# A batch-norm and triple attention kernel on one core: squares two tiles at a time, a reordered image end and statistics, and another split of the last image's additions

## The chip, the cores and the metric

The kernel runs on one core of a Trainium2 chip. The metric is the device time of one execution in microseconds (us). The core has five engines that run their own instruction streams and meet at semaphores: TensorE (PE), VectorE (DVE), ScalarE (ACT), GpSimd (POOL) and SyncE (SP), which here issues most of the DMAs.

## The reference

The input x is 16 images of 256 channels by 128 rows by 128 columns in float32 (268 MB).

```python
mean, var = x.mean((0, 2, 3)), x.var((0, 2, 3))              # for each channel, over the whole input
x_norm = (x - mean) * rsqrt(var + EPS) * bn_w + bn_b
gate(z) = sigmoid(conv7x7([max over axis 1, mean over axis 1] of z) + b)
o1 = gate over (C, W), pooled over H     # times x_norm
o2 = gate over (H, C), pooled over W     # times x_norm
o3 = gate over (H, W), pooled over C     # times x_norm
out = x + gamma * (o1 + o2 + o3) / 3
```

So x is needed twice: once for the statistics of all channels, and once for the result.

## The kernel before

An image is cut into 16 tiles of 8 rows; a tile has two halves of 128 channels, so a half tile (a "unit", 32 to an image) is 128 partitions by 1024 pixels. One whole image (`image`, 16 MB) lies in SBUF.

**Sweep 1** (16 images, a hardware loop on each engine) reads x once. For each tile:

- ScalarE squares each half with a running sum (`squares`, for the variance), 32 instructions an image (L594). The squared values themselves go to a junk tile.
- VectorE keeps the maximum over rows in PSUM (L781, L785), and sums the folded columns to `wsum` (L797, written to the tile `wmax`). At the image's end it reduces the maxima to `hmax_raw` (L805).
- GpSimd folds the columns of 11 of the 16 tiles in two or three additions (L497, L500, L504). A fold may start when VectorE has used the fold before the last (`fold_used`); the first of an image needs all folds of the image before.
- TensorE adds the rows up by transposing them onto `conv_ps` (L920), and for the five tiles of `GROUP` it transposes pixels onto `turn_ps`, which ScalarE copies out in three instructions (`COPIES`, L600).
- SP reloads a tile for the next image once all four have used it (`squared`, `max_step`, `fold_ready` or `w_grouped`, `h_summed`; L321 to L328).

At the end of an image a chain of small steps makes three pools for each channel: TensorE multiplies the five grouped copies by a row mask onto `csum_ps` (L941, waits for `grouped_out`), adds the transposed `wsum` (then `w_turned`) and the transposed `hmax` (then `pools_turned`); ScalarE copies `conv_ps` (L610) and `csum_ps` (L611) to `pools` (then `pools_out`) and sends them to HBM. VectorE must not write `wsum` of the next image before `w_turned`, and TensorE must not write `conv_ps` of the next image before `pools_out`. GpSimd adds each image's row sums to a total (`add_h`, L430).

**Between the sweeps** TensorE sums the total (L985), VectorE works out scale A and shift D of each channel, and their thirds A3 and D3, in 17 tiny dependent steps (L827 to L847), with a square root on ScalarE after the sixth (L625). ScalarE starts to normalise (L638) and TensorE to turn A and D into rows (L992) after step 17.

**Sweep 2** pools the normalised image 26 units ahead of the unit that is gated and stored. For each unit ScalarE makes the normalised and the scaled value (L638, L694), TensorE builds the three gates' sum in PSUM (L1135), VectorE multiplies (L886), GpSimd adds x (L549), SP stores and reloads. The gate over (H, W) goes through HBM (`via_s`) and comes back as rows of `pix`, 16 pixel rows (four units) a group, two buffers; SP issues these small loads in its stream of stores, at the steps in `S_ROWS`. In the last image nothing is left to pool, and VectorE takes six of the 32 additions (`DVE_ADDS`: units 9, 13, ..., 29; L904).

## Time and profile before

| | us |
|---|---|
| median of 3 runs | 2568.39 |
| the three runs | 2570.0, 2568.39, 2559.68 |
| the profiled execution | 2558.82 |
| its span in the profile | 2557.1 |

| engine | busy us | share |
|---|---|---|
| VectorE | 2415.5 | 94% |
| GpSimd | 2242.4 | 88% |
| ScalarE | 2094.3 | 82% |
| TensorE | 1981.3 | 77% |

In the profile, times of rows are microseconds from the span's start. "Idle before" is the time in which the engine did nothing ahead of an instruction, and the arrow names what ended it. Sweep 1 lasts until about 797 us, sweep 2 from about 804 us to the end.

### The profile page before, as it was taken

The numbers are of one execution on the slowest core, as the hardware profiler recorded it, in microseconds if no ns is written. First come the engines' busy times: TensorE is split into PE (matmuls) and PEld (weight loads), VectorE is DVE, ScalarE is ACT, GpSimd is POOL, SyncE is SP. The second block draws the span as 40 slices with busy tenths as digits, with TensorE's granted clock in tenths as the row PEclk, the third lists the DMA queues.
The fourth block names the chain that finished last, engine by engine and source line by source line (L and its number), as shares of the span: only waits on it lengthen the run. The fifth ranks groups of instructions, "written<-read, shape, count | busy, mean of one in ns | idle before, by whom it ended". The sixth has DMA issues, their size and how long they took to land.

```text
span 2557.1 us, 57799 instructions
## 1 busy us (share of the span) xinstructions
PE 1981.3 (77%) x20344; PEld 1405.9 (55%) x20344; DVE 2415.5 (94%) x1730; ACT 2094.3 (82%) x2554; POOL 2242.4 (88%) x1304
## 2 busy tenths in 40 slices
PE   6899899899896777777777877777677776777874
PEld 6788789889895543444434444344344443444431
DVE  7899999999998999999999999999999999999996
ACT  6788888888886788878888887888878888888875
POOL 8899999999996598888888988889888898888988
PEclk9899999999997877787777777777777777677675
DMA  9999999999970399999999999999999999999985
GB/s 329 409 411 389 361 338 371 372 335 372 364 287 13 105 325 316 326 311 317 325 324 329 324 317 320 315 317 319 313 318 313 328 324 322 321 323 324 322 308 225
DMA packets 254637, 810.74 MB, mean 317 GB/s; under 512 B 48378, under 2 KB 59940, under 8 KB 254500
## 3 DMA queue, kind: packets, MB, share of 16 engines
q1 hardware_dynamic: 251096, 802.33, 89.2%
q10 hardware_dynamic: 3404, 6.30, 0.6%
q8 instruction: 121, 1.98, 0.3%
q14 instruction: 16, 0.13, 0.0%
HBM read 532.19 MB, written 276.34 MB: 316 GB/s over the span
## 4 chain that ended last, share of the span: by engine, by line
issue 32%; POOL 28%; DMA 21%; ACT 8%; DVE 3%; SPq 3%; PE 2%; ACTq 1%; POOLq 1%; DVEq 0%
POOL image L549 21%; DMA out<-image 17%; ACT normed L594 6%; DMA image<-in_x 4%; POOL gates_sb L543 3%; SPq L382 1%; DVE wmax L859 1%; DVE cmax_b L869 1%; ACTq L594 1%; DVE scaled L886 1%; POOL ws_parts L529 1%; POOL z_h L517 1%; POOL gate_ws L532 1%; POOL scaled L497 1%; PE csum_ps L941 1%
## 5 line engine op out<-in xcount | busy, mean ns | idle before, releaser
L549 POOL TENSOR_TENSOR image<-image,scaled 128x1024 f32<-128x1024 f32 x419 | 988.5, 2367 | 177.9 <-DVE scaled L886 177.2
L638 ACT ACTIVATE normed<-image,small 128x1024 f32<-128x1024 f32 x512 | 631.4, 1235 | 157.7 <-DMA image<-in_x 118.4
L694 ACT ACTIVATE scaled<-image,small 128x1024 f32<-128x1024 f32 x496 | 613.0, 1236 | 117.5 <-POOL image L549 114.0
L594 ACT ACTIVATE normed<-image,small 128x1024 f32<-128x1024 f32 x512 | 589.0, 1150 | 72.6 <-issue 15.6
L859 DVE TENSOR_REDUCE wmax<-normed 128x16 f32<-128x2048 f32 x256 | 581.5, 2271 | 24.8 <-ACT normed L638 23.8
L1011 PE MATMUL csum_ps<-normed,mean_strip 128*32 128x128 f32 x8192 | 425.2, 343 | 229.7 <-ACT normed L638 209.0
L869 DVE TRANSPOSE_TENSOR_REDUCE cmax_b<-normed 128x64 f32<-128x2048 f32 x256 | 589.1, 2301 | 0.0
L785 DVE SCALAR_TENSOR_TENSOR gates_ps<-image,small,gates_ps 128x1024 f32<-128x1024 f32 x480 | 586.1, 1282 | 0.0
L886 DVE TENSOR_TENSOR scaled<-gates_ps,scaled 128x1024 f32<-128x1024 f32 x421 | 505.9, 1202 | 28.3 <-ACT scaled L694 23.7
L920 PE MATMUL conv_ps<-ident,image 128*128 128x128 f32 x4096 | 499.1, 285 | 24.8 <-ACT normed L611 14.7
L1011 PEld LDWEIGHTS csum_ps<-normed,mean_strip 128*32 128x32 f32 x8192 | 248.6, 132 | 463.4 <-ACT normed L638 374.3
L920 PEld LDWEIGHTS conv_ps<-ident,image 128*128 128x128 f32 x4096 | 484.0, 148 | 30.3 <-issue 26.3
L1135 PE MATMUL gates_ps<-pix,gw_stack 54*128 54x512 bf16 (+2 forms) x1024 | 405.1, 487 | 78.6 <-DMA pix<-via_s 54.1
L497 POOL TENSOR_TENSOR scaled<-image 128x1024 f32<-128x1024 f32 x176 | 418.6, 2378 | 32.5 <-DVE wmax L797 26.5
L500 POOL TENSOR_TENSOR cmax_b<-scaled 128x512 f32<-128x512 f32 x176 | 227.4, 1292 | 13.8
L1135 PEld LDWEIGHTS gates_ps<-pix,gw_stack 54*128 54x128 bf16 (+2 forms) x1024 | 62.4, 101 | 232.6 <-issue 143.4
L549 POOL TENSOR_TENSOR image<-image,gates_sb 128x1024 f32<-128x1024 f32 x75 | 178.6, 2381 | 5.9
L543 POOL TENSOR_TENSOR gates_sb<-gates_sb,scaled 128x1024 f32<-128x1024 f32 x75 | 177.2, 2362 | 4.3 <-ACT gates_sb L703 4.3
L1020 PE MATMUL conv_ps<-z_w,bands 128*64 128x128 f32 (+1 forms) x1792 | 155.8, 333 | 5.9 <-ACT gate_h_col L709 5.8
L1020 PEld LDWEIGHTS conv_ps<-z_w,bands 128*64 128x64 f32 (+1 forms) x1792 | 129.1, 171 | 50.6 <-issue 50.6
L920 PE MATMUL turn_ps<-ident,image 128*128 128x128 f32 x1280 | 155.4, 275 | 0.0
L920 PEld LDWEIGHTS turn_ps<-ident,image 128*128 128x128 f32 x1280 | 148.6, 191 | 0.0
(116 smaller groups left out, 1704.5 us busy)
## 6 DMA issues: line engine op xcount, KB each, us to landing
image<-in_x SPq DMA_DIRECT2D x256, 1024.0 KB, 7.5
out<-image SPq DMA_DIRECT2D x512, 512.0 KB, 5.2
image<-in_x SPq DMA_DIRECT2D x480, 512.0 KB, 5.0
kept_pools<-normed ACTq DMA_DIRECT2D x16, 384.0 KB, 6.4
z_h<-kept_pools SPq DMA_DIRECT2D x32, 128.0 KB, 3.5
pix<-via_s SPq DMA_DIRECT2D x240, 12.0 KB
bands<-via_lines SPq DMA_DIRECT2D x1, 2688.0 KB, 13.2
z_w<-kept_pools SPq DMA_DIRECT2D x16, 128.0 KB, 4.6
```

The source lines that it names most:

```text
L497: pool.tensor_tensor(folded[:, b], px[:, :, :, 0:W // 2], px[:, :, :, W // 2:W], ALU.add).then_inc(fold_ready, 2 * HALVES if k - 1 in GROU ...
L549: pool.tensor_tensor(image[:, r, f, :], image[:, r, f, :], product, ALU.add).then_inc(added, 1)
L594: act.activation(square_junk, image[:, k, f, :], ACT.Square, bias=col(SHIFT, f), accum_out=squares[:, n, k, f:f + 1]).then_inc(squared, 1)
L638: act.activation(normed[:, k % 2, f, :], image[:, k, f, :], ACT.Identity, scale=col(A, f), bias=col(D, f)).then_inc(normed_ready, 1)
L694: act.activation(scaled_unit(s, last), image[:, r, f, :], ACT.Identity, scale=col(A3, f), bias=col(D3, f)).then_inc(scaled_ready, 1)
L785: op = dve.scalar_tensor_tensor(out=gates_ps[:, f, :], in0=image[:, k, f, :], scalar=col(SIGN, f), in1=gates_ps[:, f, :], op0=ALU.mult, op ...
L859: dve.tensor_reduce(wmax[:, :, k * ROWS:(k + 1) * ROWS], normed[:, k % 2].rearrange("p f (r w) -> p f r w", w=W), AX.X, ALU.max).then_inc( ...
L869: dve.tensor_reduce(cmax_b[:, :, :, :, k * QUADS:(k + 1) * QUADS].rearrange("p f b r q -> p f q r b"), normed[:, k % 2].rearrange("p f (q ...
L886: dve.tensor_tensor(unit_px, gates_ps[:, f, :], unit_px, ALU.mult).then_inc(gated, 1)
L920: return pe.matmul(dst, src, ident[:, :], start=start, stop=stop, is_transpose=True, skip_group_check=True)
L1011: last = pe.matmul(csum_ps[group, 0:W], window, normed[:, k % 2, f, px:px + W], start=(at == 0 and f == 0), stop=(f == HALVES - 1), tile_p ...
L1135: last = pe.matmul(gates_ps[:, f, q * QPX:(q + 1) * QPX], gw_stack[0:rows, g, f * P:(f + 1) * P], pix[0:rows, g % 2, px:px + QPX], start=F ...
```

## The change

1. **Squares of two tiles.** ScalarE squares the same half of two neighbouring tiles in one instruction of 2048 elements: 16 an image in place of 32. The junk goes to `pix`, which sweep 1 doesn't use. A square waits for both tiles, and both are reported as squared after the second half.
2. **The image's end.** TensorE adds the transposed `wsum` first and reports `w_turned`, and multiplies the masks afterwards. ScalarE copies `conv_ps` as soon as the row sums are complete, with a semaphore of its own (`h_out`), for which the next image's sums and the running total now wait; only `csum_ps` waits for `pools_turned`.
3. **The statistics.** The sum of the squares and gamma's third are worked out first, ahead of the wait for the total; A3 and D3 come last, and the rows (`ROW_STEPS`, 15) and the first normalising no longer wait for them.
4. **The last image.** The loads of pixel rows are issued three units sooner, each behind a wait of its own for the gates that read the buffer before (`S_ROWS_LAST`); group 4 stays at step 12. VectorE's six additions are units 11, 15, ..., 31.

```diff
--- before.py
+++ after.py
@@ -69,3 +69,3 @@
     PICKERS = 1 + 1 + 3 + 4 * PICKS
-    VAR_STEPS, STAT_STEPS = 6, 17
+    VAR_STEPS, ROW_STEPS, STAT_STEPS = 7, 15, 17
     SPLIT, SIGMOIDS, STACKS = 3, 4, 3
@@ -87,2 +87,4 @@
     assert all(s >= 4 * g - 4 for s, g in S_ROWS.items() if g)
+    S_ROWS_LAST = {4 * g - 7 if 4 * g > 7 else 0: g for g in range(1, GROUPS) if g != GROUPS // 2}
+    S_ROWS_LAST[min(FIRST_S)] = GROUPS // 2
     POOLS_BACK, POOLS = min(S_MAX) + 1, range(11, 14)
@@ -96,3 +98,3 @@
     TAIL, TAIL_SLOTS = 8, 6
-    DVE_ADDS = range(TAIL + 1, 2 * TILES, 4)
+    DVE_ADDS = range(TAIL + 3, 2 * TILES, 4)
     assert TAIL % 2 == 0 and TAIL > UNITS - LEAD + 1
@@ -142,3 +144,3 @@
         h_total = normed[:, 1, 1, TPX - C:TPX]
-        square_junk = normed[:, 0, 0, :]
+        square_junk = pix[:, :, :].rearrange("p b q -> p (b q)").bitcast(F32)
         hmax = normed[:, 1, 0, 0:HALVES * W].rearrange("p (f w) -> p f w", w=W)
@@ -149,3 +151,3 @@
         z_pools = (z_h[:, 1, PAD:PAD + C], z_h[:, 0, PAD:PAD + C], z_w[:, 1, PAD:PAD + C])
-        squares = a_row[:, :, :].rearrange("p a (u t f) -> p (a u) t f", t=TILES, f=HALVES)
+        squares = a_row[:, 0:2, :].rearrange("p a (u t f) -> p (a u) t f", t=TILES // 2, f=HALVES)
 
@@ -194,2 +196,3 @@
         h_added = sem("h_added")
+        h_out = sem("h_out")
         fold_used = sem("fold_used")
@@ -366,4 +369,8 @@
                         pools_back(after)
-                    if s in S_ROWS and not (last and S_ROWS[s] == 0):
+                    if s in S_ROWS and not last:
                         spread_gate_s(j + 1 if S_ROWS[s] == 0 else j, S_ROWS[s])
+                    if s in S_ROWS_LAST and last:
+                        g = S_ROWS_LAST[s]
+                        sp.wait_ge(gates_ready, unit(j, 2 * g - 2, 0) if g > 1 else unit(j, 0, 0))
+                        spread_gate_s(j, g)
                     if goes(LEAVE_S, s, False, last):
@@ -427,3 +434,3 @@
 
-                pool.wait_ge(pools_out, n + 1)
+                pool.wait_ge(h_out, n + 1)
                 pool.wait_ge(h_added, n + 1)
@@ -588,9 +595,12 @@
             def sweep1(n, first=False):
-                for k in range(TILES):
+                for k in range(1, TILES, 2):
+                    act.wait_ge(loaded[k - 1], 16 * (n + 1))
                     act.wait_ge(loaded[k], 16 * (n + 1))
                     for f in range(HALVES):
-                        if not (first and k == 0 and f == 0):
-                            act.wait_ge(squared, tile(n, k) * HALVES + f)
-                        act.activation(square_junk, image[:, k, f, :], ACT.Square, bias=col(SHIFT, f),
-                                       accum_out=squares[:, n, k, f:f + 1]).then_inc(squared, 1)
+
+                        if not (first and k == 1 and f == 0):
+                            act.wait_ge(squared, tile(n, k - 1) * HALVES + f)
+                        act.activation(square_junk.rearrange("p (t q) -> p t q", t=2), image[:, k - 1:k + 1, f, :],
+                                       ACT.Square, bias=col(SHIFT, f), accum_out=squares[:, n, k // 2, f:f + 1]
+                                       ).then_inc(squared, 2 * HALVES - 1 if f else 1)
                     if k in COPIES:
@@ -601,2 +611,7 @@
                                        ).then_inc(grouped_out, 1)
+                act.wait_ge(h_summed, tile(n + 1, 0) * HALVES)
+                if not first:
+                    act.wait_ge(pools_kept, 16 * n)
+                    act.wait_ge(h_added, n + 1)
+                act.activation(pools[:, 0, :], conv_ps[:, 0:C], ACT.Identity).then_inc(h_out, 1)
                 act.wait_ge(h_maxed, n + 1)
@@ -606,6 +621,2 @@
                 act.wait_ge(pools_turned, n + 1)
-                if not first:
-                    act.wait_ge(pools_kept, 16 * n)
-                    act.wait_ge(h_added, n + 1)
-                act.activation(pools[:, 0, :], conv_ps[:, 0:C], ACT.Identity)
                 act.activation(pools[:, 1:3, :].rearrange("p a c -> p (a c)"), csum_ps[:, :],
@@ -613,2 +624,3 @@
                 act.wait_ge(pools_out, n + 1)
+                act.wait_ge(h_out, n + 1)
                 act.dma_start(kept[n], pools[:, :, :]).then_inc(pools_kept, 16)
@@ -625,3 +637,3 @@
             act.activation(col(RSTD, 0, 2), col(VAR, 0, 2), ACT.Sqrt).then_inc(rooted, 1)
-            act.wait_ge(stat, STAT_STEPS)
+            act.wait_ge(stat, ROW_STEPS)
 
@@ -750,2 +762,3 @@
             steps(-1, fill=True)
+            act.wait_ge(stat, STAT_STEPS)
             steps(0, first=True)
@@ -815,4 +828,3 @@
             dve.wait_ge(squared, N * TILES * HALVES)
-            dve.wait_ge(pools_turned, N)
-            dve.wait_ge(totalled, 1)
+            dve.wait_ge(w_turned, N)
             done = [0]
@@ -826,5 +838,7 @@
             count = N * H * W
-            chain(dve.tensor_scalar(two(MEAN), turn_ps[:, 0, 0:HALVES], C / count, None, ALU.mult))
             chain(dve.tensor_reduce(two(VAR), squares[:, :, :, :].rearrange("p n t f -> p f (n t)"), AX.X,
                                     ALU.add))
+            chain(dve.tensor_scalar(col(G3), col(G3), 1.0 / 3.0, None, ALU.mult))
+            dve.wait_ge(totalled, 1)
+            chain(dve.tensor_scalar(two(MEAN), turn_ps[:, 0, 0:HALVES], C / count, None, ALU.mult))
             chain(dve.tensor_tensor(two(T0), two(MEAN), two(SHIFT), ALU.add))
@@ -844,3 +858,3 @@
             chain(dve.tensor_tensor(two(D), two(BNB), two(T0), ALU.subtract))
-            chain(dve.tensor_scalar(col(G3), col(G3), 1.0 / 3.0, None, ALU.mult))
+            assert done[0] == ROW_STEPS
             chain(dve.tensor_scalar(two(A3), two(A), col(G3), None, ALU.mult))
@@ -926,3 +940,3 @@
                     if not first and k == 0:
-                        pe.wait_ge(pools_out, n)
+                        pe.wait_ge(h_out, n)
                     for f in range(HALVES):
@@ -936,2 +950,8 @@
                         group_w(n, k, first)
+                if not first:
+                    pe.wait_ge(pools_out, n)
+                pe.wait_ge(fold_used, folds(n + 1, 0))
+                for f in range(HALVES):
+                    last = turn(csum_ps[:, C + f * P:C + (f + 1) * P], wsum[:, f], start=f == 0, stop=False)
+                last.then_inc(w_turned, 1)
                 if first:
@@ -941,7 +961,3 @@
                     pe.matmul(csum_ps[:, C:2 * C], row_mask[:, MASK_AT - k * ROWS:MASK_AT - k * ROWS + P], grouped[t],
-                              start=t == 0, stop=False, skip_group_check=True)
-                pe.wait_ge(fold_used, folds(n + 1, 0))
-                for f in range(HALVES):
-                    last = turn(csum_ps[:, C + f * P:C + (f + 1) * P], wsum[:, f], start=False)
-                last.then_inc(w_turned, 1)
+                              start=False, stop=t == len(GROUP) - 1, skip_group_check=True)
                 pe.wait_ge(pools_ready, n + 1)
@@ -989,3 +1005,3 @@
 
-            pe.wait_ge(stat, STAT_STEPS)
+            pe.wait_ge(stat, ROW_STEPS)
             for i, c in enumerate((A, A + 1, D, D + 1)):
```

TensorE at the end of an image in the loop of sweep 1, before (`wmax` is the tile of `wsum`; the last two rows transpose `hmax`):

```order
L920 MATMUL conv_ps<-ident,image 128x128 x15
L941 MATMUL csum_ps<-normed,gates_sb 128x256 [waits grouped_out] x2
L940 REGISTER_ALU
L941 MATMUL csum_ps<-normed,gates_sb 128x256 [waits grouped_out] x2
L940 REGISTER_ALU
L941 MATMUL csum_ps<-gates_sb 128x256 [waits grouped_out]
L943 REGISTER_ALU
L920 MATMUL csum_ps<-ident,wmax 128x128 [waits fold_used]
L920 MATMUL csum_ps<-ident,wmax 128x128
L920 MATMUL csum_ps<-ident,normed 128x128 [waits pools_ready]
L920 MATMUL csum_ps<-ident,normed 128x128
```

The same place in the changed kernel, whose line 934 is the transpose and 961 the mask product:

```order
L934 MATMUL conv_ps<-ident,image 128x128 x15
L953 REGISTER_ALU [waits pools_out]
L934 MATMUL csum_ps<-ident,wmax 128x128 [waits fold_used]
L934 MATMUL csum_ps<-ident,wmax 128x128
L961 MATMUL csum_ps<-normed,gates_sb 128x256 [waits grouped_out] x2
L960 REGISTER_ALU
L961 MATMUL csum_ps<-normed,gates_sb 128x256 [waits grouped_out] x2
L960 REGISTER_ALU
L961 MATMUL csum_ps<-gates_sb 128x256 [waits grouped_out]
L934 MATMUL csum_ps<-ident,normed 128x128 [waits pools_ready]
L934 MATMUL csum_ps<-ident,normed 128x128
```

The two transposes of `wsum` stand ahead of the five mask products and of their wait for ScalarE's last copy; what is left between is a wait for `pools_out` of the image before.

VectorE at the end of the last image, before (L886 multiplies a unit by its gates, L904 adds x):

```order
L904 TENSOR_TENSOR image<-image,normed 128x1024 [waits gated]
L886 TENSOR_TENSOR normed<-gates_ps,normed 128x1024 [waits scaled_ready,gates_ready] x2
L886 TENSOR_TENSOR scaled<-gates_ps,scaled 128x1024 [waits scaled_ready,gates_ready] x2
L904 TENSOR_TENSOR image<-image,scaled 128x1024 [waits gated]
L886 TENSOR_TENSOR normed<-gates_ps,normed 128x1024 [waits scaled_ready,gates_ready] x4
L904 TENSOR_TENSOR image<-image,normed 128x1024 [waits gated]
L886 TENSOR_TENSOR scaled<-gates_ps,scaled 128x1024 [waits scaled_ready,gates_ready] x2
```

And in the changed kernel (there 900 and 918):

```order
L918 TENSOR_TENSOR image<-image,normed 128x1024 [waits gated]
L900 TENSOR_TENSOR scaled<-gates_ps,scaled 128x1024 [waits scaled_ready,gates_ready] x2
L900 TENSOR_TENSOR normed<-gates_ps,normed 128x1024 [waits scaled_ready,gates_ready] x2
L918 TENSOR_TENSOR image<-image,normed 128x1024 [waits gated]
L900 TENSOR_TENSOR normed<-gates_ps,normed 128x1024 [waits scaled_ready,gates_ready] x2
L900 TENSOR_TENSOR scaled<-gates_ps,scaled 128x1024 [waits scaled_ready,gates_ready] x2
L918 TENSOR_TENSOR image<-image,scaled 128x1024 [waits gated]
```

The last addition stood ahead of the last two multiplications (unit 29), and stands now behind them (unit 31).

SP in the last image, before, from group 5 on (354 and 359 load pixel rows, 376 stores a unit):

```order
L376 DMA out<-image 128x1024 [waits dve_added,added] x4
L354 DMA pix<-via_s 3x16x128
L359 DMA pix<-via_s 3x16x128
L376 DMA out<-image 128x1024 [waits dve_added,added] x4
L354 DMA pix<-via_s 3x16x128
L359 DMA pix<-via_s 3x16x128
L376 DMA out<-image 128x1024 [waits dve_added,added] x4
L354 DMA pix<-via_s 3x16x128
L359 DMA pix<-via_s 3x16x128
L376 DMA out<-image 128x1024 [waits dve_added,added] x8
```

And in the changed kernel (357, 362 and 383):

```order
L383 DMA out<-image 128x1024 [waits dve_added,added]
L357 DMA pix<-via_s 3x16x128 [waits gates_ready]
L362 DMA pix<-via_s 3x16x128
L383 DMA out<-image 128x1024 [waits dve_added,added] x4
L357 DMA pix<-via_s 3x16x128 [waits gates_ready]
L362 DMA pix<-via_s 3x16x128
L383 DMA out<-image 128x1024 [waits dve_added,added] x4
L357 DMA pix<-via_s 3x16x128 [waits gates_ready]
L362 DMA pix<-via_s 3x16x128
L383 DMA out<-image 128x1024 [waits dve_added,added] x11
L102 UNCONDITIONAL_BRANCH [waits stored16,stored17,stored15,stored18,stored14,stored19,stored13,stored20,stored12,stored21,stored11,stored22,stored10,stored23,stored9,stored24,stored8,stored25,stored7,stored26,stored6,stored27,stored5,s
```

The loads stand three stores earlier, and each has a wait for `gates_ready`.

## Rows read from the trace of the kernel before

**Rows 1.** Stretches of sweep 1: busy us, instructions, PE clock, DMA share, GB/s.
```profile
100.00:260.00 160.00, 141.70 (x1175) 138.07 (x1174) 146.64 (x146) 139.97 (x237) 146.06 (x94) 0.93 1.02 401
420.00:580.00 160.00, 144.10 (x1199) 141.16 (x1198) 153.05 (x152) 141.73 (x237) 151.24 (x98) 0.93 0.96 356
```

**Rows 2.** Who waited for whom, 100 to 680 us: us, times, longest.
```profile
PE csum_ps L941 <- ACT gates_sb L600: 53.5, 12, 6.1
DVE wmax L797 <- PE csum_ps L920: 33.5, 12, 7.1
POOL scaled L497 <- DVE wmax L797: 22.9, 19, 4.2
```

**Rows 3.** The same for SP's DMA queue, 100 to 700 us.
```profile
SPq L328 <- ACT normed L594: 227.1, 139, 2.2
```

**Rows 4.** Timeline, ends of two images: start, us, engine, line, work, [idle before].
```profile
557.32 0.42 DVE L797 TENSOR_REDUCE wmax<-cmax_b 128x16 f32<-128x256 f32 x1 [2.70 <-PE csum_ps L920]
559.62 1.15 ACT L594 ACTIVATE normed<-image,small 128x1024 f32<-128x1024 f32 x1 [1.10 <-issue]
...
598.00 2.34 DVE L805 TENSOR_REDUCE normed<-gates_ps 128x128 f32<-128x1024 f32 x2
603.62 0.36 ACT L600 ACTIVATE gates_sb<-turn_ps 128x256 f32<-128x256 f32 x1
605.10 0.42 DVE L797 TENSOR_REDUCE wmax<-cmax_b 128x16 f32<-128x256 f32 x1 [2.17 <-PE csum_ps L920]
607.19 1.15 ACT L594 ACTIVATE normed<-image,small 128x1024 f32<-128x1024 f32 x1 [1.10 <-issue]
```

**Rows 5.** Groups by line, 100 to 680 us.
```profile
L594 ACT ACTIVATE normed<-image,small 128x1024 f32<-128x1024 f32 x388 | 446.4, 1151 | 57.1 <-issue 13.4
L594 ACT ACTIVATION_READ_ACCUMULATOR normed<-image,small x387 | 72.0, 186 | 0.0
L604 ACT ACTIVATE normed<-normed,small 128x128 f32<-128x128 f32 x24 | 8.2, 389 | 0.0
```

**Rows 6.** Timeline of sweep 1, images 1 and 2, and its last image.
```profile
64.69 2.35 DVE L805 TENSOR_REDUCE normed<-gates_ps 128x128 f32<-128x1024 f32 x2
78.35 2.39 POOL L497 TENSOR_TENSOR scaled<-image 128x1024 f32<-128x1024 f32 x1 [0.64 <-DVE wmax L797]
112.50 2.35 DVE L805 TENSOR_REDUCE normed<-gates_ps 128x128 f32<-128x1024 f32 x2
124.52 0.42 DVE L797 TENSOR_REDUCE wmax<-cmax_b 128x16 f32<-128x256 f32 x1 [7.09 <-PE csum_ps L920]
...
788.53 2.35 DVE L805 TENSOR_REDUCE normed<-gates_ps 128x128 f32<-128x1024 f32 x2
```

**Rows 7.** Timeline between the sweeps.
```profile
798.00 1.28 ACT L625 ACT_TABLE_LOAD   x1 [0.66 <-ACT normed L611]
798.19 1.01 PE L985 MATMUL turn_ps<-mean_strip,normed 128*128 128x1 f32 x4 [1.76 <-POOL normed L430]
799.53 0.69 DVE L828 TENSOR_REDUCE small<-a_row 128x2 f32<-128x512 f32 x1
803.12 0.23 DVE L846 TENSOR_SCALAR small<-small 128x2 f32<-128x2 f32 x1
803.65 4.64 ACT L638 ACTIVATE normed<-image,small 128x1024 f32<-128x1024 f32 x4 [2.40 <-DVE small L847]
```

**Rows 8.** Timeline of the last image.
```profile
2503.13 1.60 POOL L529 TENSOR_TENSOR ws_parts<-gate_ws,ws_parts 128x192 bf16<-128x192 f32 x1
...
2517.61 7.97 POOL L549 TENSOR_TENSOR image<-image,normed 128x1024 f32<-128x1024 f32 x3 [2.30 <-DVE normed L886]
2538.11 3.33 POOL L549 TENSOR_TENSOR image<-image,scaled 128x1024 f32<-128x1024 f32 x1
2541.75 1.87 PE L1135 MATMUL gates_ps<-pix,gw_stack 112*128 112x512 bf16 x4 [3.40 <-DMA pix<-via_s]
2549.31 4.63 POOL L549 TENSOR_TENSOR image<-image,scaled 128x1024 f32<-128x1024 f32 x2
```

## The prediction

> **What bounds the kernel now.** I read stretches of sweep 1 first, then the waits, the timeline of an image's end, and last the gap between the sweeps and the last image. The stretches [rows 1] show a DMA share of 1.02 and 0.96, which looks like a kernel bound by HBM. Their rates say otherwise: from 100 to 260 us the core read 401 GB/s, from 420 to 580 us only 356, at the same work for each image. So the loads can be faster than they are used, and something else sets the pace after 260 us.
>
> The waits name it. SP's queue of reloads waits most for ScalarE's squares, 227 us in 139 waits [rows 3]. VectorE waits 33.5 us in 12 image ends for TensorE's products on csum_ps, GpSimd 22.9 us for VectorE [rows 2]. The timeline closes the loop [rows 4]: VectorE reduces its maxima at 598.00, but ScalarE copies the fifth group only at 603.62, since its squares run late; TensorE's last mask waits for it (53.5 us in 12 ends [rows 2]), the transposes of wsum follow, and VectorE stands 2.17 us until 605.10. ScalarE itself never rests: from the first square of one image (559.62) to that of the next (607.19) is 47.57 us, the period of the whole sweep. The early images are a little slower: VectorE's last reduction stands at 112.50 in image 1 and at 788.53 in image 15 [rows 6], 676.0 us for 14 images, 48.3 each. Image 2 alone lost 7.09 us at 124.52, because ScalarE had also copied the bands.
>
> **Squares and image end, together.** Now 32 squares take 1.151 + 0.186 + about 0.03 us each [rows 5], 43.7 of the 47.57 us. One of 2048 elements isn't in the trace. From 128 elements (0.389, L604) to 1024 (1.151) an element costs 0.85 ns [rows 5], which gives 2.02 us; two whole durations give 2.30. With 0.22 around it, 16 squares are 36 to 40 us. ScalarE then waits for VectorE's maxima at each image's end, and comes back to squares some 6 us after these began, the chain of small steps being the one between 603.62 and 607.19 [rows 4] with the masks in it. With 0.8 us of copies its demand is 43 to 47 us; I take the slope, 43. It drops out as the bound. The transposes of wsum no longer wait for it, so VectorE's wait of 2.17 us goes as well.
>
> What is late next: VectorE's own work is 605.10 - 557.32 - 2.17 = 45.61 us an image [rows 4]. GpSimd's can be read from image 1, where VectorE had no wait for wsum and GpSimd ran through: VectorE's reductions of maxima stand at 64.69 and 112.50, 47.81 us apart, and GpSimd was idle 0.64 us at 78.35 [rows 6]. I read that idle time as a tile that had not landed, since image 1 begins in the stretch where loads are short. Without it 47.17 us are left, which still hold GpSimd's short wait at an image's end, where the first fold needs VectorE's last use. GpSimd becomes the bound at 47.2 us, only 0.4 to 0.6 us below ScalarE's 47.57 to 47.8. The large gain on ScalarE is mostly spare time. TensorE stood 4.5 us at each end for ScalarE's copy [rows 2], 53.5 over 12, and keeps most of that as slack.
>
> Sum: 14 images x 47.18 = 660.5 against 676.0, 15.5 us less. Six of these are image 2 and its 7.09 us wait. Image 1 and the start are bound by loads and folds and stay. Bounds: 14 x 47.81, if the 0.64 us is no load but part of the loop, gives 6.5 us; 14 x 46.9, if half the wait at the image's end goes, gives 19.4 us.
>
> Reloads of even tiles now start one tile later, since both squares are reported at once. The buffer holds 16 tiles, 47 us, against one tile of 3 us: nothing.
>
> **Between the sweeps.** From T = 788.53, VectorE's last reduction, to ScalarE's first normalising at 803.65 [rows 6, 7] are 15.12 us. New chain: maxima done T+2.4; ScalarE's two scalings 0.7, T+3.1; TensorE has by then done wsum's transposes and is in the masks until about T+3.8, then hmax's transposes 0.6, T+4.4; the total's products 1.0 (798.19), and VectorE's mean starts T+5.5. GpSimd's last add_h and ScalarE's copy of the row sums, which stand in this chain now, are done before. The sum over squares (799.53, 0.69 and the step's gap) is off the path. Four steps of 0.2 (a like step of A3 at 803.12 takes 0.23) end at T+6.3. Here ScalarE's table load stands in the way: it began 0.66 us behind the copy of csum_ps (798.00, 1.28 long) and was hidden; now that copy ends near T+5.0 and the load near T+6.9. Root T+7.2, eight steps of 0.2, T+8.9. Dropping gamma's third, A3 and D3 (803.12 to 803.65 and 0.2) is in that count. Saved 6.2 us. Bounds: 4.5 with masks and transposes at half clock, 7.2 with the load hidden.
>
> **The last image.** GpSimd adds without a pause from 2517.61 (unit 14) to 2553.94, 14 additions in 36.33 us [rows 8]. Alone one takes 2.33 (4.63 for the last two); beside VectorE's four additions it loses 3.7 us, 0.93 for each, as in the 3.33 at 2538.11. Moved by two units, unit 14 on has 13 on GpSimd and 5 on VectorE: 30.3 + 4.7 = 35.0, 1.4 us less. Before it GpSimd has one more addition where it stood idle 2.30 us, and its split (2503.13, 1.60 us for 192 elements) is no longer beside VectorE's unit 9. I take 0.8 us of that. Together 2.2 us; bounds 0, if the extra addition pushes the start back by 1.4, and 3.5.
>
> The Trainium skill ("SBUF — State Buffer", "Who interferes with whom") says that a VectorE instruction with two SBUF inputs and a GpSimd instruction that reads SBUF exclude each other for the whole instruction. By it each of the five would cost GpSimd the 1.0 us seen at 2538.11, and the term would be 1.9 instead of 2.2 us; over the stretch the rows show 0.93 [rows 8].
>
> Pixel rows three units sooner: TensorE waits for them at units 20, 24 and 28 (3.40 us at 2541.75), but GpSimd has no pause there, so they are worth nothing by themselves. They matter as cover: VectorE's unit 31 must be added before GpSimd's unit 30 ends. VectorE loses the wait for those gates, and GpSimd takes 7.97 us for three additions beside one of VectorE's. The new waits for gates_ready stand ahead of a store; the gates of unit s+2 are built right behind the product of unit s (1.87 us for two units), GpSimd's addition of s takes 2.33, so SP is released in time. What would be queued behind is a store and, through the buffer, nothing in the last image.
>
> **Sum.** 15.5 + 6.2 + 2.2 = 23.9 us. The profiled execution took 2558.82 us, 9.6 below the median of the runs shown; against it 2534.9, against the median 2544.5, which I forecast. The rest of sweep 2 starts earlier and keeps its pace.
>
> **Rivals.**
> - *The folds already run at 47.8.* The 0.64 us is VectorE's lateness and comes back in every image. For it: GpSimd waits 22.9 us for VectorE in 19 places [rows 2]. Against: 12 of these are image ends and most others follow VectorE's wait for wsum. Saved 6.5 + 6.2 + 2.2 = 14.9: 2553.5 us. Chance 0.11.
> - *The loads are the bound.* DMA share stays at 0.96 while moving 356 GB/s [rows 1]. If 359 GB/s (16.78 MB read and 0.39 written in 47.8 us) were the limit once the first stretch is over, images 6 to 15 would keep 47.8: 10 x 0.6 = 6 us less saved, 2550.5. Against it stand 160 us at 401. Chance 0.08. The Trainium skill ("SBUF — State Buffer", "Summary: rules for kernel authors") puts transfers from HBM at about 358 GB/s; by that rule this rival would be the forecast. The trace disagrees, with 401.
> - *The double square saves nothing* (the slower side). If one took two full cycles, 2.73 us, ScalarE would need 6 + 43.7 + 0.8 = 50.5 us an image, because it now also waits for VectorE's maxima. 14 x 50.5 = 707, 31 us more; less 8.4 from the other parts, 2591 us. It decides from 2.53 us a square upwards. Against it the slope. Chance 0.04.
> - *The split of the last image backfires or the reordered end does not shorten* (VectorE's unit 31 ends last, the masks at half clock hold up the gap). 4 us of the sum go: 2548.5. Chance 0.05.
>
> **Chances.** Forecast 0.72, with its own range 2535 to 2551. What a measurement can tell from no change is 0.5%, 12.8 us: the forecast is beyond it save for a tenth, the second and fourth rival beyond it, the first just beyond. Faster 0.81, same 0.14, slower 0.05. Range 2530 to 2557: the low end is a gain of 29 (all upper bounds) from the lowest run, the high end a gain of 11 (all lower bounds) from the median.
>
> **What would show it.** In the profile after: squares of about 2.0 us, ScalarE idle at each image's end until VectorE's maxima; VectorE's wait for csum_ps gone, and its waits for GpSimd's folds in its place; reductions of maxima 47.2 us apart; first normalising 9 us behind the last of them; GpSimd's last addition that of unit 30 and near the end. Wrong it would be by a DMA wait ahead of folds or maxima in images 3 to 15, by a square of 2.5 us or more, or by a period that stays at 47.6.

## The result

| | before | changed |
|---|---|---|
| median of 8 runs, us | 2563.85 | 2546.72 |
| lowest, highest | 2558.36, 2570.0 | 2540.55, 2550.16 |
| the profiled execution | 2558.82 | 2547.52 |
| its span | 2557.1 | 2545.8 |

The ratio of the changed kernel to the one before is 0.9924, with a 95% interval from 0.9912 to 0.9937: 16 to 23 us less, 19 in the middle. It is estimated from the single runs and is not the quotient of the two medians, which is 0.9933 (17.1 us) and lies inside the interval; the ratios of the experiments below are of the same kind.

The stages of the two profiled executions, from VectorE's first reduction of maxima in an image (the first row of [rows 6] and its like):

| us | before | changed |
|---|---|---|
| image 1's reduction | 112.5 | 113.3 |
| image 15's reduction | 788.5 | 771.1 |
| from one image's to the next, mean of 14 | 48.29 | 46.99 |
| from the last to the first normalising | 15.1 | 9.1 |
| from there to the end | 1753.5 | 1765.6 |

So 23.5 us are gained by the first normalising, where 21.7 were forecast (15.5 + 6.2), and 12 of them are missing at the end of this execution. The experiments have to say which part of the change gives the 23.5, and where the 12 went.

The waits of the changed kernel, 100 to 680 us (us, times, longest), to be read against [rows 2]:

```profile
ACT normed L619 <- DVE normed L818: 77.2, 13, 7.1
PE csum_ps L934 <- DVE wmax L810: 64.6, 12, 6.2
DVE wmax L810 <- POOL cmax_b L511: 9.5, 12, 0.8
POOL scaled L504 <- DVE wmax L810: 7.8, 13, 0.6
```

VectorE's wait for csum_ps is gone. ScalarE, which before stood on average only 1.1 us for TensorE and 1.1 us for its own issuing at an image's end, now stands 6 us there for VectorE's maxima; VectorE waits for GpSimd's folds; GpSimd has only its 0.6 us for VectorE's last use left. The lines of ScalarE in the same view of the kernel before:

```profile
ACT normed L594 <- issue: 13.4, 12, 1.2
ACT normed L610 <- PE csum_ps L920: 13.2, 12, 1.6
```

In image 1 of the changed kernel, GpSimd's fold at the place where it had stood 0.64 us before (78.35 in [rows 6]):

```profile
79.19 2.39 POOL L504 TENSOR_TENSOR scaled<-image 128x1024 f32<-128x1024 f32 x1 [1.05 <-DMA image<-in_x]
```

An image's end in the timeline, against [rows 4]:

```profile
582.83 0.42 DVE L810 TENSOR_REDUCE wmax<-cmax_b 128x16 f32<-128x256 f32 x1
583.17 2.35 DVE L818 TENSOR_REDUCE normed<-gates_ps 128x128 f32<-128x1024 f32 x2
583.30 0.69 PE L934 MATMUL csum_ps<-ident,wmax 128*128 128x128 f32 x2 [5.95 <-DVE wmax L810]
583.39 2.35 POOL L504 TENSOR_TENSOR scaled<-image 128x1024 f32<-128x1024 f32 x1 [0.60 <-DVE wmax L810]
583.79 3.42 PE L961 MATMUL csum_ps<-normed,gates_sb 128*128 128x256 f32 x8
585.55 0.69 ACT L619 ACTIVATE normed<-normed,small 128x128 f32<-128x128 f32 x2 [6.95 <-DVE normed L818]
587.48 0.38 PE L934 MATMUL csum_ps<-ident,normed 128*128 128x128 f32 x2
587.90 0.60 ACT L622 ACTIVATE normed<-csum_ps 128x512 f32<-128x512 f32 x1 [1.66 <-PE csum_ps L934]
588.00 0.41 DVE L810 TENSOR_REDUCE wmax<-cmax_b 128x16 f32<-128x256 f32 x1
589.55 2.01 ACT L603 ACTIVATE pix<-image,small 128x2048 f32<-128x2048 f32 x1 [1.05 <-issue]
```

TensorE transposes wsum 0.05 us after VectorE's last use, the masks follow, and the transposes of hmax end the chain at 587.86. VectorE's first use in the next image (588.00) stands behind GpSimd's fold, not behind TensorE. The squares, against the first two of [rows 5]:

```profile
L603 ACT ACTIVATE pix<-image,small 128x2048 f32<-128x2048 f32 x199 | 399.2, 2006 | 32.6 <-issue 12.7
L603 ACT ACTIVATION_READ_ACCUMULATOR pix<-image,small x199 | 36.8, 185 | 0.0
```

One of 2048 elements takes 2.006 us, where the slope had given 2.02. The gap between the sweeps, against [rows 7]:

```profile
771.12 2.35 DVE L818 TENSOR_REDUCE normed<-gates_ps 128x128 f32<-128x1024 f32 x2
775.54 0.50 PE L1001 MATMUL turn_ps<-mean_strip,normed 128*128 128x1 f32 x4
776.16 0.16 DVE L843 TENSOR_SCALAR small<-turn_ps 128x2 f32<-128x2 f32 x1 [2.18 <-PE turn_ps L1001]
777.00 1.28 ACT L637 ACT_TABLE_LOAD   x1 [0.66 <-ACT normed L622]
778.60 0.17 DVE L850 RECIPROCAL small<-small 128x2 f32<-128x2 f32 x1 [1.50 <-ACT small L637]
780.18 4.64 ACT L650 ACTIVATE normed<-image,small 128x1024 f32<-128x1024 f32 x4 [1.68 <-DVE small L858]
```

The mean starts 5.0 us behind the last reduction, and the table load (777.00) does end later than VectorE's four steps: the root waits for it, as forecast. The last image, against [rows 8]:

```profile
2501.71 4.68 POOL L556 TENSOR_TENSOR image<-image,scaled 128x1024 f32<-128x1024 f32 x2 [2.47 <-DVE scaled L900]
2506.35 7.99 POOL L556 TENSOR_TENSOR image<-image,normed 128x1024 f32<-128x1024 f32 x3
2514.30 3.33 POOL L556 TENSOR_TENSOR image<-image,scaled 128x1024 f32<-128x1024 f32 x1
...
2527.90 14.29 SPq L383 DMA_DIRECT2D out<-image  x8
2535.91 3.25 DVE L918 TENSOR_TENSOR image<-image,scaled 128x1024 f32<-128x1024 f32 x1
2538.04 3.31 POOL L556 TENSOR_TENSOR image<-image,scaled 128x1024 f32<-128x1024 f32 x1
```

GpSimd adds without a pause from 2501.71 to 2541.35: 15 additions in 39.6 us. VectorE's last starts at 2535.91 and lasts 3.25 us where alone it takes 1.22: it stands behind GpSimd's until 2538.0, runs, and in that time GpSimd's next is held up, which makes 3.31 of 2.33. The end of the program comes 4.45 us behind GpSimd's last addition; before the change it came 3.2 us behind it.

### The profile page after: what moved, and what is told of

Same layout as the page of the kernel before. It is cut to its first block, busy times and chain, and to the rows that moved or that the text cites. A ratio compares the mean times of both kernels' runs of the same rounds, so it can differ in the third digit from the quotient of the medians.

```text
span 2545.8 us, 56958 instructions
## 1 busy us (share of the span) xinstructions
PE 1976.3 (78%) x20344; PEld 1395.0 (55%) x20344; DVE 2427.3 (95%) x1730; ACT 1997.2 (78%) x2042; POOL 2242.1 (88%) x1304
## 4 chain that ended last, share of the span: by engine, by line
POOL 43%; DMA 25%; issue 18%; DVE 7%; SPq 3%; PE 2%; ACT 1%; POOLq 1%; ACTq 0%; DVEq 0%
DMA out<-image 19%; POOL image L556 19%; POOL scaled L504 13%; DMA image<-in_x 5%; POOL cmax_b L507 4%; DVE gates_ps L798 4%; POOL gates_sb L550 3%; SPq L389 1%; DVE cmax_b L883 1%; DVE wmax L873 1%; DVE scaled L900 1%; POOL z_h L524 1%; POOL cmax_b L511 1%; PE conv_ps L1036 1%; DMA via_s<-ws_parts 1%
## 5 line engine op out<-in xcount | busy, mean ns | idle before, releaser
L650 ACT ACTIVATE normed<-image,small 128x1024 f32<-128x1024 f32 x512 | 632.0, 1236 | 197.2 <-DMA image<-in_x 148.8
L603 ACT ACTIVATE pix<-image,small 128x2048 f32<-128x2048 f32 x256 | 513.6, 2006 | 45.7 <-issue 14.8
L934 PE MATMUL conv_ps<-ident,image 128*128 128x128 f32 x4096 | 467.7, 274 | 9.5 <-DMA image<-in_x 9.5
L934 PEld LDWEIGHTS conv_ps<-ident,image 128*128 128x128 f32 x4096 | 454.4, 142 | 10.8 <-issue 7.6
```

Source lines behind the costliest of these rows:

```text
L603: act.activation(square_junk.rearrange("p (t q) -> p t q", t=2), image[:, k - 1:k + 1, f, :], ACT.Square, bias=col(SHIFT, f), accum_out=sq ...
L650: act.activation(normed[:, k % 2, f, :], image[:, k, f, :], ACT.Identity, scale=col(A, f), bias=col(D, f)).then_inc(normed_ready, 1)
L934: return pe.matmul(dst, src, ident[:, :], start=start, stop=stop, is_transpose=True, skip_group_check=True)
```

## The experiments

All were timed beside the kernel before on their own chip; ratios are to it. "Spacing" is the mean distance of VectorE's reductions over images 1 to 15, "gap" the time to the first normalising, "sweep 2" from there to the end, each from one profile.

| kernel | median us | before, same chip | ratio, 95% | spacing | gap | sweep 2 |
|---|---|---|---|---|---|---|
| squares | 2535.40 | 2555.83 | 0.9924 (0.9909 to 0.9939) | 46.99 | 10.8 | 1757.3 |
| end | 2553.87 | 2555.83 | 0.9992 (0.9979 to 1.0005) | 47.52 | 21.6 | 1749.1 |
| stats | 2554.18 | 2555.83 | 0.9998 (0.9987 to 1.0008) | 48.14 | 13.7 | 1756.6 |
| adds | 2557.21 | 2555.83 | 1.0006 (0.9995 to 1.0017) | 48.29 | 14.5 | 1749.2 |
| full_again | 2536.84 | 2557.96 | 0.9920 (0.9898 to 0.9942) | 46.98 | 9.4 | 1755.1 |
| ses | 2535.68 | 2557.96 | 0.9916 (0.9897 to 0.9934) | 47.00 | 9.2 | 1755.9 |
| swap | 2535.68 | 2557.96 | 0.9910 (0.9887 to 0.9933) | 47.01 | 9.5 | 1753.5 |
| fewer | 2522.87 | 2557.96 | 0.9866 (0.9845 to 0.9886) | 46.23 | 10.0 | 1760.4 |
| six_swap | 2514.37 | 2565.95 | 0.9797 (0.9773 to 0.9820) | 45.19 | 8.0 | 1764.6 |
| before_again | 2569.84 (one) | 2565.95 | | 48.29 | 14.2 | 1764.7 |

**Each part alone.** `squares` has only the double squares and their junk tile:

```diff
-                for k in range(TILES):
-                    act.wait_ge(loaded[k], 16 * (n + 1))
+                for k in range(1, TILES, 2):
+                    act.wait_ge(loaded[k - 1], 16 * (n + 1))
+                    act.wait_ge(loaded[k], 16 * (n + 1))
...
-                        act.activation(square_junk, image[:, k, f, :], ACT.Square, bias=col(SHIFT, f),
+                        act.activation(square_junk.rearrange("p (t q) -> p t q", t=2), image[:, k - 1:k + 1, f, :],
```

> Part 1 alone: one square for two tiles, the image's end and all else as before. Theory (ScalarE's squares set the pace, and the masks wait only because they run late): ScalarE has its last group copied before VectorE's maxima, so masks and the transposes of wsum are through in time, and VectorE's reductions of maxima stand 47.0 us apart, as in the full change; 14 images take 658 us against 676; gain 16 to 18 us less what the gap does not give. Rival (both the squares and the order at the image's end are needed): the chain of masks, transposes and two copies still holds VectorE's first use of wsum, the spacing stays at 47.4 us or more and the gain is under 8 us.

Measured: the whole effect, 0.9924. VectorE's reductions over images 1 to 15 in the trace (count, duration, first and last start; the last is a second half, 1.15 us behind the first):

```profile
L808 DVE TENSOR_REDUCE normed<-gates_ps x30: 1214/1215/1217, 113.2 to 772.2; 128x128 f32<-128x1024 f32 x30
```

The masks had waited for ScalarE's fifth group only because the squares ran late. With the old order at the image's end the chain is through in time. In this kernel the copy is made with the row sums still running, 578.43 against a mask at 581.32:

```profile
578.43 0.36 ACT L603 ACTIVATE gates_sb<-turn_ps 128x256 f32<-128x256 f32 x1
579.59 1.89 PE L944 MATMUL csum_ps<-normed,gates_sb 128*128 128x256 f32 x8
581.32 0.59 PE L944 MATMUL csum_ps<-gates_sb 128*128 128x256 f32 x2
```

`end` has only the new order at the image's end and the early copy:

```diff
-                        pe.wait_ge(pools_out, n)
+                        pe.wait_ge(h_out, n)
...
+                for f in range(HALVES):
+                    last = turn(csum_ps[:, C + f * P:C + (f + 1) * P], wsum[:, f], start=f == 0, stop=False)
+                last.then_inc(w_turned, 1)
...
-                pe.wait_ge(fold_used, folds(n + 1, 0))
-                for f in range(HALVES):
-                    last = turn(csum_ps[:, C + f * P:C + (f + 1) * P], wsum[:, f], start=False)
-                last.then_inc(w_turned, 1)
```

> Part 2 alone: the transposes of wsum ahead of the masks and the early copy of the row sums, squares still one tile each. Theory (ScalarE sets the pace): VectorE's wait of 2.2 us at csum_ps goes, but the spacing stays at ScalarE's 47.5 us, and only image 2 gains its 7.1 us wait, so 5 us together. Rival (the order at the image's end was the pace): spacing 47.0 us, VectorE waits for folds, gain over 14 us.

Measured: 0.9992, no change that can be told. VectorE's wait did not go, though the theory said so: 17.6 us are left of 33.5 [rows 2]. Two waits of 100 to 680 us, and ScalarE's copies of csum_ps at the ends of two images:

```profile
PE csum_ps L950 <- ACT gates_sb L601: 70.0, 12, 5.9
DVE wmax L800 <- PE csum_ps L923: 17.6, 9, 2.2
```

```profile
555.56 0.60 ACT L613 ACTIVATE normed<-csum_ps 128x512 f32<-128x512 f32 x1 [0.89 <-PE csum_ps L923]
603.39 0.60 ACT L613 ACTIVATE normed<-csum_ps 128x512 f32<-128x512 f32 x1 [0.88 <-PE csum_ps L923]
```

TensorE still stands for ScalarE's copy, and is so late with the next image that VectorE waits for its transposes there. The spacing of 47.52 is a mean of two stretches: VectorE's reductions stand 47.0 us apart up to image 6, while it runs ahead, and then 47.8, ScalarE's own period (603.39 - 555.56, and within 0.1 us of that from image 1 to image 15). So ScalarE holds the pace here too. VectorE finishes image 15 ten microseconds sooner (778.3 for 788.5) and gives 6.4 back in the gap, 21.6 us, because ScalarE is still squaring. The 3.8 us that are left at the first normalising lie within the interval of the ratio.

`stats` has only the reordered statistics:

```diff
-            chain(dve.tensor_scalar(two(MEAN), turn_ps[:, 0, 0:HALVES], C / count, None, ALU.mult))
             chain(dve.tensor_reduce(two(VAR), squares[:, :, :, :].rearrange("p n t f -> p f (n t)"), AX.X,
                                     ALU.add))
+            chain(dve.tensor_scalar(col(G3), col(G3), 1.0 / 3.0, None, ALU.mult))
+            dve.wait_ge(totalled, 1)
+            chain(dve.tensor_scalar(two(MEAN), turn_ps[:, 0, 0:HALVES], C / count, None, ALU.mult))
```

> Part 3 alone: the statistics reordered. Theory: the sum over squares (0.9 us) and gamma's third, A3 and D3 (0.2, 0.27, 0.27) leave the path between the sweeps: 15.1 us from VectorE's last reduction to the first normalising become 13.6, gain 1.5 us, which a timing of the whole cannot tell from nothing. Rival on sweep 2: its length in this execution (1753 us in the profile before, 1766 in that after the full change) is chance from execution to execution; then it may be anywhere from 1750 to 1770 here, where sweep 2 has the very code of before. If the loss of 12 us there comes from the change, it is 1753 here within 2.

Measured: the gap 13.7 us, 1.4 less than the 15.1 of the first profile of before, but the other two kernels with the old gap have 14.5 and 14.2. The time doesn't tell it from nothing. Over the squares alone, parts 2 and 3 together shorten the gap from 10.8 to between 9.1 and 9.5. Sweep 2 took 1756.6 us, which fits chance (1750 to 1770) and not a price of the change (1753 within 2).

`adds` has only VectorE's additions moved:

```diff
-    DVE_ADDS = range(TAIL + 1, 2 * TILES, 4)
+    DVE_ADDS = range(TAIL + 3, 2 * TILES, 4)
```

> VectorE's additions in the last image on units 11 to 31 in place of 9 to 29, pixel rows as before. Theory: GpSimd ends 1.5 us sooner, counted from ScalarE's last sigmoid of the gate over rows, but SP stores unit 30 ahead of unit 31 and both at once, so the end comes 4.4 us behind GpSimd's last addition in place of 3.2: gain 0.2 us as in the full change. Rival (pixel rows sooner are needed to keep VectorE ahead): VectorE's unit 31 ends after GpSimd's unit 30 and the end is 1 us later than before.

Measured: 1.0006, nothing. The end of its timeline:

```profile
2536.72 1.86 PE L1135 MATMUL gates_ps<-pix,gw_stack 112*128 112x512 bf16 x4 [3.38 <-DMA pix<-via_s]
2537.77 2.36 DVE L886 TENSOR_TENSOR normed<-gates_ps,normed 128x1024 f32<-128x1024 f32 x2 [0.27 <-PE gates_ps L1135]
2542.51 2.88 DVE L904 TENSOR_TENSOR image<-image,scaled 128x1024 f32<-128x1024 f32 x1
2544.27 3.32 POOL L549 TENSOR_TENSOR image<-image,scaled 128x1024 f32<-128x1024 f32 x1
```

TensorE still waits 3.38 us for pixel rows, VectorE only 0.27, and its unit 31 ends at 2545.39 ahead of GpSimd's unit 30 at 2547.59. So the rows need not come sooner for this split. The end comes 4.4 us behind GpSimd's last addition, as in the full change. GpSimd ends 118.7 us behind the last sigmoid of the row gate; before it was 121.6, so it gains 2.9 us where 1.5 were expected.

**Where the 12 us went.** The same code again, for a second profile:

> The full change once more, for a second profile beside the others. Theory (sweep 2 differs by chance): from the first normalising to the end between 1749 and 1760 us, as in the five kernels with the same steady loop, in place of the 1766 of the first profile. Rival (something in the change lengthens sweep 2 by 10 us): 1766 again.

Measured: 1755.1 us for sweep 2 instead of 1765.6. The ratio, 0.9920, agrees with the first. Then the kernel before again:

> The kernel before once more, for a second profile. If sweep 2's length is chance: anywhere from 1749 to 1766 us from the first normalising to the end; sweep 1 spacing 48.3 and the gap of 15.1 us as in the first profile.

Its sweep 2 took 1764.7 us; in the first profile it had taken 1753.5. Six profiles with that same code in sweep 2 (before, `squares`, `end`, `stats`, `ses`, `before_again`) lie between 1749.1 and 1764.7. `before_again` and `six_swap` ran on one chip and agree within 0.1 us; the first four kernels of the table ran on another and the next four on a third, each four within 8.2 us of one another. On one chip `full_again` and `ses`, with the new and the old code of the last image, differ by 0.8 us. So the 12 us between the two first profiles are less than the 15.6 that unchanged code shows over several chips, though more than any two profiles of one chip differ by, and no run shows them to be a price of the change. How much of it is the chip and how much the single execution stays open. What the timings leave is 19 us of the 23.5 that the profiles show at the first normalising; their interval ends at 22.6, that of `full_again` (15 to 26) takes the 23.5 in.

**The last image.** `ses` is the change without part 4 (`DVE_ADDS` and the loads of pixel rows as before):

> Parts 1, 2 and 3, the last image as before. Theory: first normalising at 780 us as in the full change; the ratio to before within 0.1% of that of the full change and of the squares alone (0.9924), since part 4 gives 0 to 1 us and parts 2 and 3 another 1.6 us over the squares alone. Rival: the last image's split is worth the 2.2 us of the prediction, then this is 0.1% slower than the full change in the same job.

Measured: 0.9916, within the interval of `full_again`: in the time of the whole, part 4 can't be told from nothing. The profiles can be laid side by side from ScalarE's last sigmoid of the row gate, here with unit 12 of the kernel before (2512.96):

```profile
2432.30 0.46 ACT L709 ACTIVATE gate_h_col<-conv_ps,small 128x256 f32<-128x256 f32 x1
2512.96 2.35 POOL L549 TENSOR_TENSOR image<-image,scaled 128x1024 f32<-128x1024 f32 x1
```

```profile
2421.24 0.45 ACT L721 ACTIVATE gate_h_col<-conv_ps,small 128x256 f32<-128x256 f32 x1
```

| us from the last sigmoid, means | unit 12 starts | GpSimd's last addition ends | the program ends |
|---|---|---|---|
| old split, six profiles | 80.6 | 121.6 | 124.7 (123.6 to 126.1) |
| new split, four (the first, `full_again`, `adds`, `fewer`) | 79.4 | 119.1 | 123.5 (124.6, 123.7, 123.1, 122.7) |
| new split, last two stores exchanged (`swap`, `six_swap`) | 79.6 | 119.3 | 122.5 (123.1, 121.9) |

GpSimd ends 2.5 us sooner with the new split, and the program 1.2. These are means of profiles that scatter by 2.5 us, and differences of this size are estimates. `swap` is the full change with the last two stores exchanged:

```diff
+                    t = {UNITS - 2: UNITS - 1, UNITS - 1: UNITS - 2}.get(s, s) if last else s
-                    r, f = divmod(s, HALVES)
-                    late = dve_adds(s + 1) if last else 0
-                    sp.wait_ge(added, unit(j, r, f) + 1 - late)
+                    r, f = divmod(t, HALVES)
+                    late = dve_adds(t + 1) if last else 0
+                    early = last and s == UNITS - 2
+                    sp.wait_ge(added, unit(j, r, f) + 1 - late - early)
```

> The full change, but SP stores unit 31, which VectorE adds, ahead of unit 30, GpSimd's last. Theory (the end is lost to two stores that start together): the DMA engines no longer stand idle ahead of a burst of two, the end comes 3.2 us behind GpSimd's last addition in place of 4.5, gain 1.3 us against the full change. Rival (the store's landing is fixed): 4.5 us again.

Measured: the DMA engines' share in 40 slices of the last 10.8 us of the full change, and of the last 9.6 us of this one:

```profile
DMA  9999999999970059989200000049999999992000
```

```profile
DMA  9999999999999500499999999993007999960000
```

In the first the engines stand idle for six slices and then move two units, since unit 31, ready at 2539.16, is queued behind unit 30, ready at 2541.35; in the second unit 31 has gone ahead and only one is left. The end comes 3.18 us behind GpSimd's last addition, 1.3 us sooner. In the time of the whole, 0.9910 against 0.9920, that is inside the intervals.

**What bounds sweep 1 now.** `fewer` leaves out two of GpSimd's six third foldings:

```diff
         def third(i):
-            return i % 2 == 0
+            return i % 2 == 0 and i not in (4, 8)
```

> The full change, but two of the six third foldings of an image (0.73 us each on GpSimd) are left out, and VectorE sums 0.26 us longer for each. Theory (GpSimd is the bound of sweep 1 after the change, VectorE 1.4 us behind it): GpSimd's demand falls from 47.0 to 45.5, VectorE's rises to 46.1; the spacing of VectorE's reductions falls to 46.2, and 14 images gain 11 us. Rival (the loads or ScalarE's wait for the maxima hold the spacing at 47.0): no gain, or 0.5 us for each image more, as VectorE works longer.

Measured: spacing 46.23, and the time 14 us below `full_again`, 10.5 of them from the spacing. The waits of 100 to 660 us:

```profile
POOL scaled L504 <- DVE wmax L810: 17.1, 12, 1.5
```

VectorE no longer waits for folds, GpSimd waits for VectorE: the bound has moved on. `six_swap` takes the next step, a sixth grouped tile, with the stores of `swap`:

```diff
-    GROUP = (1, 4, 7, 10, 13)
+    GROUP = (1, 3, 6, 8, 11, 13)
-    GROUPED = (8, 6, 6, 6, 6)
+    GROUPED = (6, 6, 4, 6, 4, 6)
-    COPIES = {GROUP[1] + 1: (0, 1), GROUP[3] + 1: (2, 3), GROUP[4] + 2: (4,)}
+    COPIES = {5: (0, 1), 9: (2, 3), 15: (4, 5)}
```

> The full change with the last two stores swapped, and a sixth tile of each image grouped: tiles 1, 3, 6, 8, 11 and 13 go through TensorE and ScalarE, GpSimd folds 10 tiles in place of 11. Theory (after the change GpSimd is the bound, VectorE 1.4 us behind, ScalarE and TensorE have slack): GpSimd's demand falls to 43 us an image, VectorE's to 45.2, TensorE's rises to 45.7 because its next image begins after the masks; the spacing of VectorE's reductions becomes 45.3 to 45.8 in place of 47.0, 14 images gain 17 to 24 us against the full change, 2513 to 2520 us where that takes 2537. Rival (the loads are the bound): at 359 GB/s the spacing stays at 47.0 and nothing is gained.

Measured: spacing 45.19, ratio 0.9797, 2514.37 us, faster than both kernels. Stretches of sweep 1, as in [rows 1], and who waits, 100 to 640 us:

```profile
100.00:260.00 160.00, 154.13 (x1333) 150.55 (x1332) 159.57 (x157) 129.82 (x140) 144.21 (x93) 0.99 1.03 410
420.00:580.00 160.00, 152.19 (x1285) 147.51 (x1285) 159.57 (x156) 125.88 (x137) 142.92 (x92) 0.97 0.97 376
POOL scaled L507 <- DVE wmax L813: 37.1, 12, 3.3
PE csum_ps L937 <- DVE wmax L813: 23.1, 10, 2.8
```

VectorE is busy 159.57 of 160 us. It is the bound, at 45.19 us against the 45.2 worked out; TensorE at 45.7, which I had allowed for, still has slack. The spacing is a little below the 45.3 to 45.8 that were expected. The loads move 376 GB/s where before the change they moved 356 at nearly the same DMA share (0.97 and 0.96), so that share did not mean that the loads were the bound.

## Why the prediction was right, and where not

**What bounds the kernel.** Right. ScalarE's squares held the pace: making them cheaper alone gives the whole effect (`squares`), while moving the transposes ahead halves the wait that stood in view and gives nothing that can be told (`end`). One reading was too strong: ScalarE did rest, 2.2 us at each image's end, and its period was not always 47.57 us: six of the 14 from copy to copy took 48.4 to 48.5, the wait for TensorE being 1.58 us there in place of 0.65. By busy time it even looked the least likely of three: 141.7 of 160 us, against 153.1 of VectorE and 151.2 of GpSimd [rows 1, second line]. Most of its idle time stood in pieces of 0.1 us ahead of the single squares (57.1 us before 388 of them, 13.4 of these at the images' ends [rows 5]), which no list of waits shows.

**Squares and image end.** The term was 15.5 us; the profiles give 18.2 (676.0 against 657.8). The spacing of 47.18 came out at 46.99. GpSimd's wait at an image's end is not the cause, being 0.6 us in both kernels; where the 0.2 us went stays open, and over 14 images it is the 2.7 us by which the term was too small. The reading of the 0.64 us as a tile that had not landed fits: in the changed kernel's profile the same fold stands 1.05 us for a load (79.19). From 100 us on GpSimd's 13 waits are 0.6 at most and stand at the images' ends, so the first rival is out. The second, a bound by the loads, is out by `fewer` and `six_swap`. The third is out by the 2.006 us. Two sums are slightly off: 14 times 47.81 leaves 6.7 us, not 6.5, and all upper bounds together give 30, not 29; neither moves the forecast. The step that failed here is the part played by the order at the image's end: the prediction took VectorE's wait of 2.17 us away because the transposes no longer wait for the masks. The squares alone take it away, with the transposes still behind the masks.

**Between the sweeps.** Right in size and in its links: 9.06 us where 8.9 were worked out, with the table load in the way. But 4.3 of the 6.0 us gained come with the squares, since ScalarE is no longer late; 1.7 are left for parts 2 and 3, to which the prediction's chain had given all of it.

**The last image.** Right for GpSimd, too large for the end. GpSimd's 15 additions from unit 12 on take 39.6 us; 15 times 2.33 and 0.93 for each of VectorE's five give 39.6, so that rate held. In the two first profiles unit 12 starts 80.5 us behind the last sigmoid, 80.7 before, and GpSimd ends 1.5 us sooner; over all profiles it starts 1.1 us sooner and ends 2.5 us sooner, where 2.2 were forecast. What failed is a step that the prediction didn't have: SP stores unit 30 ahead of unit 31, both move at once, and the landing grows from 3.2 to 4.5 us. So about 1.2 of the 2.2 us are left at the program's end, and with the stores exchanged 2.2. The rule of the Trainium skill ("SBUF — State Buffer", "Who interferes with whom"), that the two kinds of additions exclude each other, shows in the rows of the last image: VectorE's addition at 2535.91 ends at 2539.16, 1.1 us behind the end of GpSimd's at 2538.0, and GpSimd's next is held for 1.0 us. Five such holds of 3.31 - 2.33 us would be 4.9 us; over the whole stretch the rows give 4.7.

**The sum.** 23.9 us were forecast, 19 measured with an interval of 16 to 23, so the sum is somewhat too large. The terms do not explain it: by the profiles the first normalising comes 23.5 us sooner, more than the 21.7 of the forecast, and the last image gives about 1 us less than its term. Together that makes 24.7. The 19 measured are some 5 us less, 2 to 9 by the interval. The steady part of sweep 2, which was taken as unchanged, scatters by more than that from profile to profile; whether the 5 us went there stays open. The forecast of 2544.5 us came within 2.2 us of the 2546.72 measured, and that is in part luck: it was counted from the median of three runs, 2568.39, and the median of eight is 2563.85, so that a start 4.5 us too high made up for a gain that was too large.

## What to carry to other kernels

An engine whose wait is in view need not be the one to relieve: ask which engine in the loop hardly waits, and count the time from one of its instructions to the next and not its busy time alone. Reordering the work around the wait gave nothing that can be told, making the work of the engine behind it cheaper gave all. Before relieving it, work out the demand of every other engine for one turn of the loop, because the gain ends at the next one (47.0, then 46.2, then 45.2 us here), and the spare time of the relieved engine is what pays for the next step. In the last microseconds the order of the stores counts as well: 1.3 us here, beside 2.5 from the split of the additions.

## What was not expected of the hardware

With VectorE's last additions close behind GpSimd's, each kind lasts up to 3.3 us, in place of 1.2 and 2.3. Sweep 2 of the same code took 1749 to 1765 us in executions on several chips, so two profiles can't price a change of under 15 us there. The loads moved 401 GB/s from 100 to 260 us before the change, and 410 in every kernel with the double squares.
